# Stack constants on VectorE, and layer 2's rotary rotation by moving partitions

## What was changed

VectorE sets the stack constants: buffer 0 before it waits for the weights, buffers 1 and 2 behind the first two prologues and the third normalisation. Where heads have 16 dimensions only the rows of ones are set, since the turned scores now read 99 partitions and not 128; with heads of 8 the zero rows are set as well. Layer 2 drops the two rotated weight matrices; ScalarE copies the projection with its bias to SBUF, and VectorE forms the products with cosine and sine, reading the other 64 partitions for the sine, and adds them. The prologue of layer 2 has four jobs and not six, and the split of the queries starts at head 6 and not 7.

```diff
 
     HD, H, G, NG, VW = cfg["dim"], 16, 4, 4, 32
     R = 6 * HD
-    M0 = 96
+    M0, PADDED = 96, HD == 8
+    TURNED = P if PADDED else M0 + 3
     KK = H * HD // P
     NP, NE = cfg["n_pro"], cfg["n_epi"]
     LOADS = 9
...
 
                         pool.wait_ge(S["normed"], c + 1)
                         add_bias(nc, keep, fns["bias"], c * QT, QT).then_inc(S["biased"], 1)
-                links = [0]
-
-                def linked(ins):
-                    links[0] += 1
-                    ins.then_inc(S["stack_link"], 1)
-                    pool.wait_ge(S["stack_link"], links[0])
-
-                def set_stack(b):
-                    for stack in (qs, ks):
-                        if R < M0:
-                            linked(nc.gpsimd.memset(stack[b][32:64, :, :], 0.0))
-                            linked(nc.gpsimd.memset(stack[b][64:128, :, :], 0.0))
-                        else:
-                            linked(nc.gpsimd.memset(stack[b][M0:P, :, :], 0.0))
-                    nc.gpsimd.memset(ks[b][M0:M0 + 3, :, :], 1.0).then_inc(S["stack_set"], 1)
-                    pool.wait_ge(S["stack_set"], b + 1)
-                set_stack(0)
                 pool.wait_ge(S["setup"], 1)
                 for n in range(2):
                     rstds(n)
-                    pool.wait_ge(S["rstd"], n + 1)
-                    set_stack(n + 1)
                     split_ready("k", n)
                     if not split_slots:
                         split_ready("q", n)
...
                         if p:
                             for j in schedule_pro(h):
                                 pro_copy(j, batch(i, k + 2))
+                            for j in schedule_pro(h - 1) if fns.get("pro_more") else ():
+                                fns["pro_more"](dve, j, c + 2)
                             if h in split_slots:
                                 split_matrix(h - split_slots[0], dve, nc.vector.tensor_tensor, "q", c + 2)
                         if e:
...
                     nc.vector.memset(v[b][:, :, :, HD + 1:VW], 0.0)
                 nc.vector.memset(mpart[:, :, :], 0.0)
                 nc.vector.tensor_copy(identb[:, :], keep["ident"][:, :]).then_inc(S["setup"], 1)
+                links = [0]
+
+                def set_stack(b):
+                    if PADDED:
+                        for stack in (qs, ks):
+                            nc.vector.memset(stack[b][32:64, :, :], 0.0)
+                            ins = nc.vector.memset(stack[b][64:128, :, :], 0.0)
+                        links[0] += 1
+                        ins.then_inc(S["stack_link"], 1)
+                        dve.wait_ge(S["stack_link"], links[0])
+                    nc.vector.memset(ks[b][M0:M0 + 3, :, :], 1.0).then_inc(S["stack_set"], 1)
+                set_stack(0)
                 dve.wait_ge(S["weights"], 16 * len(fns["weights"]))
                 if fns.get("bias"):
                     gate_bias(nc, dve, S, keep, fns["bias"], fns["gate"])
...
                     normed(n)
                     for j in range(NP):
                         pro_copy(j, batch(0, n))
+                        if fns.get("pro_more"):
+                            fns["pro_more"](dve, j, n)
                     for r in range(len(split_slots)):
                         split_matrix(r, dve, nc.vector.tensor_tensor, "q", n)
                 norm(2)
                 normed(2)
+                for b in (1, 2):
+                    set_stack(b)
                 for h in range(16):
                     row_max(h, batch(0, 0))
                 iterations(dve, body)
...
                     for t in range(QT):
 
                         mm = nc.tensor.matmul(tscore[h % 2][:, t * SEQ:(t + 1) * SEQ],
-                                              ks[buf][:, h, t * P:(t + 1) * P], qs[buf][:, h, :],
+                                              ks[buf][0:TURNED, h, t * P:(t + 1) * P], qs[buf][0:TURNED, h, :],
                                               start=not mask, stop=True, skip_group_check=bool(mask))
                     mm.then_inc(S["tscores"], 1)
 
...
 
     def make(nc, keep, bufs, S):
         sb, pro, epi = bufs["sb"], bufs["pro"], bufs["epi"]
-        wq, wqr, wk, wkr, wv, wo = w = [sb(n, [P, KT, D]) for n in ("wq", "wqr", "wk", "wkr", "wv", "wo")]
+        wq, wk, wv, wo = w = [sb(n, [P, KT, D]) for n in ("wq", "wk", "wv", "wo")]
         weights = [(w[i][:, :, :], dram[L + n].rearrange("(k p) m -> p k m", p=P))
-                   for i, n in enumerate(("wq", "wqr", "wk", "wkr", "wv", "wo"))]
-        biases = [sb(n, [P, 2]) for n in ("bq", "bqr", "bk", "bkr")]
-        weights += [(b[:, :], dram[L + n]) for b, n in zip(biases, ("bq", "bqr", "bk", "bkr"))]
+                   for i, n in enumerate(("wq", "wk", "wv", "wo"))]
+        biases = {n: sb("b" + n, [P, 2]) for n in "qk"}
+        weights += [(biases[n][:, :], dram[L + "b" + n]) for n in "qk"]
         bv, bo = sb("bv", [P, D]), sb("bo", [P, D])
 
         tables = [sb(n, [P, SEQ]) for n in ("cosq", "sinq", "cosk", "sink")]
...
         h, hT, oT = sb("h", [P, QT, D]), sb("hT", [P, KT, SEQ]), sb("oT", [P, KT, SEQ])
         cT = [sb(f"cT{i}", [P, KT, SEQ]) for i in range(3)]
         turned, mixed = sb("turned", [P, KT, SEQ]), sb("mixed", [P, KT, SEQ])
+        plain = {n: sb("plain" + n, [P, KT, SEQ]) for n in "qk"}
 
         def pro_fill(pe, j, n, rnd, buf):
 
             if j == 0:
                 pe.wait_ge(S["stream"][buf], 16 * (rnd + 1))
-            if j < 2:
-                return project(nc, pro, (wk, wkr)[j], cT[buf], range(KT))
+                return project(nc, pro, wk, cT[buf], range(KT))
+            if j == 1:
+                return turn(nc, keep, pro, h)
             if j == 2:
-                return turn(nc, keep, pro, h)
-            if j < 5:
-                return project(nc, pro, (wq, wqr)[j - 3], hT, range(KT))
+                return project(nc, pro, wq, hT, range(KT))
             return project_rows(nc, pro, cT[buf], wv, 0, D)
 
         def pro_copy(eng, j, n, buf):
-            if j == 2:
+            if j == 1:
                 return nc.scalar.copy(flat(hT[:, :, :]), pro[:, :])
-            if j == 5:
+            if j == 3:
                 return nc.vector.tensor_tensor(
                     bufs["v"][buf][:, :, :, 0:HD], pro[:, :].rearrange("p (t h v) -> p t h v", t=QT, h=H),
                     bv[:, :].rearrange("p (h v) -> p h v", h=H).unsqueeze(1).to_broadcast([P, QT, H, HD]), ALU.add)
-            which, rotated = ("k", j == 1) if j < 2 else ("q", j == 4)
-            at = (2 if which == "k" else 0) + rotated
-            to = turned if rotated else mixed
+            which = "k" if j == 0 else "q"
+
+            wait(eng, S[which + "_ready"], n)
             for k in range(KT):
-                ins = nc.vector.scalar_tensor_tensor(out=to[:, k, :], in0=pro[:, k * SEQ:(k + 1) * SEQ],
-                                                     scalar=biases[at][:, k:k + 1], in1=tables[at][:, :],
-                                                     op0=ALU.add, op1=ALU.mult)
-            if not rotated:
-                return ins
-            ins.then_inc(S["rope"], 1)
-            eng.wait_ge(S["rope"], 2 * n + (1 if which == "k" else 2))
-
-            wait(eng, S[which + "_split"], n)
+                ins = nc.scalar.activation(plain[which][:, k, :], pro[:, k * SEQ:(k + 1) * SEQ], ACT.Identity,
+                                           bias=biases[which][:, k:k + 1])
+            return ins
+
+        def pro_more(dve, j, n):
+
+            if j not in (0, 2):
+                return
+            which, cos, sin = ("k", tables[2], tables[3]) if j == 0 else ("q", tables[0], tables[1])
+            dve.wait_ge(S["pro_copied"], 4 * n + j + 1)
+            wait(dve, S["q_ready" if which == "k" else "k_ready"], n if which == "k" else n + 1)
+
+            def both(table, rows):
+                return table[rows, :].unsqueeze(1).to_broadcast([rows.stop - rows.start, KT, SEQ])
+            low, high = slice(0, 64), slice(64, P)
+            nc.vector.tensor_tensor(mixed[:, :, :], plain[which][:, :, :], both(cos, slice(0, P)), ALU.mult)
+            nc.vector.tensor_tensor(turned[low, :, :], plain[which][high, :, :], both(sin, high), ALU.mult)
+            nc.vector.tensor_tensor(turned[high, :, :], plain[which][low, :, :], both(sin, low), ALU.mult
+                                    ).then_inc(S["rope"], 1)
+            dve.wait_ge(S["rope"], 2 * n + (1 if which == "k" else 2))
+
+            wait(dve, S[which + "_split"], n)
             nc.vector.tensor_tensor(bufs["whole"][which][:, :], flat(mixed[:, :, :]), flat(turned[:, :, :]),
                                     ALU.add).then_inc(S[which + "_ready"], 1)
-
-            eng.wait_ge(S[which + "_ready"], n + 1)
-            return nc.vector.memset(keep["scratch"][:, 1:2], 0.0)
 
         def epi_fill(pe, j, n, buf):
             if j == 0:
...
```

(16 more changed lines are left out.)

## The computation

```python
def rotate_half(x):
    x1, x2 = jnp.split(x, 2, axis=-1)
    return jnp.concatenate([-x2, x1], axis=-1)
...
q = proj(query, Wq, bq)
k = proj(key, Wk, bk)
v = proj(value, Wv, bv)
...
q = q * cos + rotate_half(q) * sin
k = k * cos + rotate_half(k) * sin
attn = jnp.einsum('bhqd,bhkd->bhqk', q, k) * scale
attn_w = jax.nn.softmax(attn, axis=-1)
out = jnp.einsum('bhqk,bhkd->bhqd', attn_w, v)
```

## The kernel as it stood

| what | value |
|---|---|
| time, median of 3 runs (range) | 5659.25 us (5653.58 to 5660.77) |
| the profiled execution: time, span | 5659.69 us, 5657.7 us |
| busy share PE, VectorE, ScalarE, GpSimd | 74%, 53%, 36%, 24% |
| granted TensorE clock, whole span | 0.874 |
| 3379 to 3860 us (layer 2's loop): busy PE, VectorE, ScalarE, GpSimd | 375.51, 314.40, 159.53, 126.56 us |
| 17 to 92.4 us (layer 0's head): busy PE, VectorE, GpSimd | 31.74, 39.67, 54.43 us |
| 555 to 672 us (latent attention's head): busy PE, VectorE, GpSimd | 23.23, 38.24, 62.91 us |
| 3290 to 3379 us (layer 2's head): busy PE, VectorE, GpSimd | 38.47, 47.80, 44.94 us |

### Profiler output for the unedited kernel

The page is one execution under the profiler, slowest core; times in us unless marked ns, Lnnn a source line. Parts: engine busy times, 40 slices in busy tenths (PEclk is TensorE's granted clock), DMA queues, the critical chain, the costliest instruction groups (busy, mean ns, idle before and its releaser), DMA issues. The chain is left out here.

```text
span 5657.7 us, 85098 instructions
## 1 busy us (share of the span) xinstructions
PE 4198.1 (74%) x24860; PEld 2902.2 (51%) x24861; DVE 2975.7 (53%) x8546; ACT 2063.5 (36%) x4644; POOL 1335.9 (24%) x1650
## 2 busy tenths in 40 slices
PE   4777388818928999996556737777979999985706
PEld 3554255515715777774435625554646666663305
DVE  5665377613444555555562256664225656555586
ACT  2776134302204555553111203333114444442371
POOL 5443411140040000002774432221100000000061
PEclk8999688859969999998678969998989999997858
DMA  4442322131225000001107843332000000001001
GB/s 113 90 88 57 103 51 48 37 133 57 64 74 176 6 4 6 4 4 39 41 4 186 221 117 75 75 74 50 0 26 5 6 6 4 6 5 42 0 0 60
DMA packets 217172, 305.15 MB, mean 54 GB/s; under 512 B 38231, under 2 KB 174255, under 8 KB 208754
## 3 DMA queue, kind: packets, MB, share of 16 engines
q1 hardware_dynamic: 178930, 257.02, 17.4%
q0 software_dynamic: 27648, 36.18, 2.7%
q10 hardware_dynamic: 10368, 9.44, 0.5%
HBM read 191.27 MB, written 138.94 MB: 58 GB/s over the span
## 5 line engine op out<-in xcount | busy, mean ns | idle before, releaser
L481 DVE TENSOR_REDUCE L1nmax<-L1score 128x2 f32<-128x512 f32 x256 | 174.7, 683 | 235.4 <-PE L1score L376 235.4
L1746 POOL DMA_INDIRECT x_slots<-L1fh,L1fslot_of x256 | 255.4, 998 | 79.4 <-issue 79.1
L1047 DVE TENSOR_REDUCE L3nmax<-L3score 128x1 f32<-128x512 f32 x256 | 173.9, 680 | 164.3 <-PE L3score L373 164.3
L314 ACT COPY L3pT<-L3ptp 128x512 f32<-128x512 f32 x256 | 150.1, 586 | 282.4 <-PE L3ptp L389 282.3
L1632 PE MATMUL L3fb<-L3fdownT,x 128*128 128x256 f32 x384 | 87.4, 389 | 216.4 <-DVE x L1600 216.2
L1055 ACT ACTIVATE L1prob<-L1score,L1nmax 128x256 f32<-128x256 f32 x512 | 239.4, 479 | 14.2 <-issue 12.0
L2410 DVE CUSTOM_DVE_ANT_0 L0masked<-L0score,L0maskrows 128x256 f32<-128x256 f32 x512 | 192.2, 420 | 75.4 <-issue 72.2
L2507 ACT ACTIVATE L0fprobT<-L0ftscore 128x512 f32<-128x512 f32 x256 | 147.5, 603 | 198.8 <-PE L0ftscore L2602 197.2
L2415 DVE TENSOR_REDUCE L0fnmax<-L0fscore 128x2 f32<-128x512 f32 x256 | 172.7, 684 | 86.7 <-PE L0fscore L2585 85.4
L489 PE MATMUL L1work<-L1stream,L1wkv 128*128 128x256 f32 x512 | 123.1, 384 | 123.8 <-DMA L1stream<-in_ctxT 121.5
L155 POOL TENSOR_TENSOR L3rstd<-L3mv,eps 128x2 f32<-128x2 f32 x48 | 9.3, 195 | 842.5 <-DVE L3mv L188 842.5
(11 more groups left out here) (522 smaller groups left out, 11484.9 us busy)
## 6 DMA issues: line engine op xcount, KB each, us to landing
L1fwgu<-in_L1fwgu SPq DMA_DIRECT2D x64, 384.0 KB, 3.9
L0ks<-k_parts SPq DMA_DIRECT2D x96, 128.0 KB
L1fwd<-in_L1fwd SPq DMA_DIRECT2D x64, 192.0 KB, 4.1
L2ks<-k_parts SPq DMA_DIRECT2D x96, 128.0 KB
x_slots<-L1empty SPq DMA_DIRECT2D x8, 1344.0 KB, 15.3
L1fxs<-x_slots SPq DMA_DIRECT2D x64, 168.0 KB, 4.3
m_slots<-L0fnothing SPq DMA_DIRECT2D x9, 1024.0 KB, 11.2
moe0rows<-m_slots SPq DMA_DIRECT2D x72, 128.0 KB, 2.0
```

What stands on the lines that cost most here:

```text
L314: nc.scalar.copy(pT[p][:, :, :].rearrange("p a b -> p (a b)"), ptp[:, :]).then_inc(S["pT_copied"], 1)
L481: return nc.vector.tensor_reduce(nmax[:, p, :], bank[:, :].rearrange("p (t k) -> p t k", t=QT), AX.X, ALU.max, negate=True)
L1047: return nc.vector.tensor_reduce(nmax[:, p, 0:1], bank[:, :], AX.X, ALU.max, negate=True)
L1746: nc.gpsimd.indirect_dma_start(dram["x_slots"], bass.IndirectOffsetOnAxis(slot_of[par][:, t, k:k + 1], 0), h[par][:, t, :], None, bounds_c ...
```

## A guess before measuring

The prediction took layer 2's loop to be bound by a ring through one batch's queries. Gains of 50 (loop), 8 (layer 0), 15 (layer 2 prologue) and 13 us (latent attention) sum to 86 us, giving 5573 us, range 5530 to 5615.

## Timing with the edit

The kernel now needs 1.6% less time.

The changed kernel takes 5569.92 us (median of 4 runs, 5559.10 to 5577.35) against 5660.01 us before: ratio 0.9841, 95% interval 0.9822 to 0.9859. The forecast was 5573 us, 5530 to 5615.

The account below looks back on a forecast made before the run.

Parts of the forecast that it names:

- The ring of the queries: Layer 2's attention loop: one batch's queries bound a 36.2 us turn, 10.4 us DMA plus 25.8 us first score to last split.
- 3.5 us a turn, 50 us in all: Layer 2's loop: the query split ends some 3.5 us earlier rather than 5, over 14 turns 50 us.
- VectorE paces heads 5 to 9: Layer 2's loop: k and q each need four VectorE operations near 0.69 us, one 2.8 us block between row maxima.
- 6.5 us, twice, in each of three attentions: Prologues: VectorE's two normalisations take 7.28 us during GpSimd's stack clears, 0.73 us afterwards; 6.5 us gained each.
- as forecast (15): Layer 2's prologue: 15 us gained from faster normalisations, after deducting VectorE's constants and batch 1's later load.
- less the constants now set on VectorE, less batch 1's later load: Prologue gains: deductions for constants ahead of the first row maxima and the later load, leaving 8 us layer 0, 15 layer 2.
- forecast 8 and 13: Layer 0's prologue gains 8 us; its latent attention gains 13 us as SyncE's 21.39 us of slot clears start earlier.

## Review

### Why the prediction was right, and where it was right for a wrong reason

The kernel got faster mainly because layer 2's loop turns in 32.19 us instead of 35.48: 42.9 us of the 90. Its head (the prologues ahead of the loop) gave 16.3 us more, and nearly all of both comes from the new rotation, which alone takes the kernel to a ratio of 0.9891 and shortens that head by 15.0 us. The rest is the stack constants, which alone give 0.9951, in the heads of layer 0 and of the latent attention.

**The ring of the queries: right.** The prediction said that a turn is the DMA of the split queries (10.4 us) plus the way from the first score to the last split, and that only the second part would shrink. The DMA part was 10.32 us before and 10.41 after; the way to the next store fell from 25.13 to 21.77.

**3.5 us a turn, 50 us in all: right in kind, 7 us too large.** The forecast was 3.5 us over 14 turns. The turn gave 3.3 us, between 14 stores, so over 13 intervals rather than 14. Each term was on the ring. With the plain projections made twice, which puts TensorE's 3.98 us back, a turn grew by 2.25 us; with the split of the queries back at heads 7 to 10 it grew by 1.71 us. These two make more than the 3.3 us that were won. The difference fits the costlier block on VectorE, which was not put back by itself.

**VectorE paces heads 5 to 9: right in part, and mis-sized.** VectorE's block for q was reckoned at four times 0.69, 2.8 us, and takes 3.7, because one half-height product takes 1.55 us beside GpSimd's split of k. TensorE waits for VectorE's row maxima 36.3 us in the loop, against 16.6 before. The sum had no term for what TensorE does behind such a wait: its value projection, at a granted clock of 0.50 in one turn of the trace, took 2.89 us a turn on average instead of 1.99. With the cosine products alone, 5.0 us less of VectorE in a turn, those waits fell to 0.3 us, the value projection took 1.89 us in every turn, and the turn fell by 2.65 us. VectorE does not pace the turn alone: TensorE's added work lengthened it too.

**6.5 us, twice, in each of three attentions: true of VectorE's rows, not the heads' account.** The forecast took the gain of two faster normalisations per head, less what the new settings cost. The normalisations did fall from 7.28 to 0.73 or 0.74 us everywhere.

In layer 2 the head lost 16.3 us, as forecast (15), but not for this: with the constants alone it lost nothing, with the new rotation alone 15.0 us. The failing step was the sum's netting, "less the constants now set on VectorE, less batch 1's later load": with the constants alone the third normalisation came 12.2 us earlier, two settings of ones took 8.7 us back before the first row maximum, and the row maxima reached TensorE 2.7 us later, behind the late load of batch 1. Nor do 15 us follow from the terms named: twice 6.5 is 13, and both nettings make it less. The sum left out what two prologues lose with the second projections. With the rotation alone the stretch from the first normalisation to the second fell from 31.0 to 23.6 us; its two rotated projections had taken 3.72 us (at a granted clock of 0.53) and 1.99, and the first, with VectorE's steps around it, had stood ahead of the transpose that the queries' projection needs. Two errors cancelled, and the 15 was luck.

In layer 0 and the latent attention the heads shortened by 11.1 and 16.9 us (forecast 8 and 13), with the constants alone by 12.3 and 15.9. There the rows before show another limit than VectorE's slow normalisation: GpSimd's own queue. GpSimd in layer 0's head before, timeline:

```profile
35.16 0.74 POOL L2302 TENSOR_TENSOR L0rstd<-L0rstd,mhalf 128x2 f32<-128x2 f32 x1
35.96 3.51 POOL L2354 MEMSET L0qs<- 32x4096 bf16 x1
39.52 3.54 POOL L2354 MEMSET L0ks<- 32x4096 bf16 x1
43.12 3.54 POOL L2355 MEMSET L0ks<- 3x4096 bf16 x1
46.74 1.26 POOL L2183 TENSOR_TENSOR L0kpart<-L0kwhole,L0zeros 128x512 bf16<-128x512 f32 x1
...
55.68 1.16 POOL L2188 TENSOR_TENSOR L0qpart<-L0qleft,L0qpart 128x512 bf16<-128x512 f32 x1
56.79 0.19 POOL L2300 TENSOR_TENSOR L0rstd<-L0mv,eps 128x2 f32<-128x2 f32 x1
```

Between one batch's `rstd` (the scale that a normalisation waits for) and the next, GpSimd is never idle for more than 0.1 us: three settings, 10.7 us, then the splits of keys and queries, then the next scale. VectorE had the next batch's mean and variance ready at 56.04, before GpSimd came to them. So by these rows a faster normalisation alone would not have brought the next one forward; taking the settings out of that queue did. The stretch from the first normalisation to the third fell from 43.7 to 27.9 us, by 15.8 and so by more than twice 6.5. Another 5.9 us went ahead of the first normalisation, and their cause stays open: before, GpSimd stood idle for 7.27 us ahead of its first scale, and the profile names no releaser. The latent attention's GpSimd shows the same queue, with five settings, 17.8 us, between two scales; there the stretch fell from 44.1 to 28.5 us. In layer 2 GpSimd had 11.33 us of idle time ahead of the second scale, so there the slow normalisations did count. No run took the slow normalisations away and left the settings in GpSimd's queue, so this share is read from the rows and not tested.

**The rule behind the normalisations.** The Trainium skill, in SBUF — State Buffer, section "SBUF: two separate sides", says that a GpSimd operation and a VectorE operation in a mode that uses both of VectorE's ports take a shared port pair as an exclusive lock, held for a whole instruction, so that the second to start is blocked. The blocking agrees with the traces, which do not show the mode: with the constants back on GpSimd in the new places, the third normalisation of each head, which met the settings, took 7.27 to 7.28 us, the span of two of them at 3.5, and the first two, which met none, 0.73.

**Engine or place.** With GpSimd setting the constants in the new places the kernel took 5573.77 us, ratio 0.9856, against 0.9841 for the whole change, and their intervals overlap. The latent attention's head, where all five settings per buffer remain, shows the place by itself: it fell from 108.2 to 97.8 us with GpSimd and to 91.3 with VectorE, so there the place was worth 10.4 us and the engine 6.5. The engine counts because SyncE's slot clears wait for the third normalisation, which met GpSimd's settings and took 7.27 us. In layers 0 and 2 the new places came together with one setting per buffer instead of three, and no run separates the two.

### What to carry to other kernels

When transfers close a ring over several engines, find the two ends of the compute part and cost every engine's work between them; taking work from one engine pays only as far as what replaces it stays off the same stretch. A prologue's constants belong behind the work that the next prologue waits for, in whichever engine's queue, and away from operations that they slow; what they hold up behind them must be netted against the gain in each place separately. A sum that comes out right is no proof of its terms: run the parts alone.

### What the runs showed of the hardware that was not expected

- The half-height sine product for q took 1.55 us in all 16 batches and the same for k 0.69. Beside the slow one GpSimd's last split operation of k ran, at 1.49 us instead of 1.16: each waited for the other in turn. When the q projection came 2 us later, with the projections made twice, the product took 0.69 us and the split 1.16 in the loop. The Trainium skill, in SBUF — State Buffer, section "SBUF: two separate sides", says that a VectorE operation with two SBUF inputs takes part in the lock on the port pair shared with GpSimd, against a GpSimd operation that reads SBUF. The traces agree: the product reads the plain queries and the sine table, the split two parts of k.
- TensorE's work behind a VectorE stall ran slower. Behind a wait of 2.39 us the value projection took 3.12 us at a granted clock of 0.50, the lower level of 1.2 GHz, after 1.00 while TensorE was busy ahead of the wait, and over the loop one of its matmuls took 526 ns on average, against 393 before, while the granted clock of the loop fell from 0.91 to 0.87. With the projections made twice, TensorE's granted clock in the loop was 0.93 (3347 to 3800 us), and the same projection took 1.89 us behind a wait of 1.49. With the cosine products alone, where the waits for row maxima are gone, it took 1.89 us in every turn. Fewer matmuls came with slower ones.
- Setting 3 partitions of 4096 bf16 ones took 3.47 us on VectorE, as long as on GpSimd (3.51). Zeros on 32 or 64 partitions, which the profile shows as 2048 uint32, took 1.76.
